# A different order for the opening of a recurrent-plus-experts kernel

### What does this kernel compute?

```python
xn = layernorm(x)                                    # (4, 256, 512)
u, gate = split(xn @ W_in.T)                         # 1024 channels each
u = silu(causal_conv4(u) + conv_b)
dt, B, C = split(u @ Wx.T, [32, 48])                 # each RMS-normed
delta = softplus(rmsnorm(dt) @ Wdt.T + dt_bias)
for t in range(256):                                 # state: (batch, 1024, 16)
    state = exp(delta[t] * A) * state + (delta[t] * u[t]) * B[t]
    y[t]  = sum_n state * C[t]
s = ((y + u * D) * silu(gate)) @ W_out.T
selected = argmax(softmax(xn @ gate_w.T + gate_b))   # one of 8 experts
f = xn @ expert_w[selected].T + expert_b[selected]
out = x + s * silu(f)
```

### What was edited?

In the prologue, tiles 2 and 3 are transposed into the idle `dA0` banks behind the last input projection, and tiles 4 and 5 (`mp`, `dA1`) with the first two router tiles between the norm matmul and the delta projection, where the first gate tile stood. The first gate tile moves to the end of step 0, the second to step 1, and their copies to steps 1 and 2. U 2 and U 3 swap banks, and the second half of the first delta projection goes to `wp` instead of `yp`, so that the router tiles, which lie in `yp`, wait for the convolutions instead of for the softplus. The second half of the first softplus has its PSUM readers ahead of the first decay factors. `dA0` is cleared in the prologue after its tiles were copied. Tile 7 is normed behind the first scan and ahead of the products of step 0.

```diff
@@ -121,14 +121,15 @@
     at[-1] = [("LN", 0), ("LN", 1), ("LF", 0), ("LF", 1), ("T", 0), ("T", 1), ("TA", 0), ("TA", 1),
               ("LN", 2), ("LN", 3), ("LF", 2), ("LF", 3),
               ("U", 0), ("UA", 0), ("UC", 0), ("U", 1), ("UA", 1), ("UC", 1), ("SU", 0),
-              ("U", 2), ("UA", 2), ("UC", 2), ("SU", 1), ("U", 3), ("UA", 3), ("UC", 3), ("SU", 2), ("SU", 3),
-              ("LN", 4), ("LN", 5), ("LF", 4), ("LF", 5), ("X", 0), ("XS", 0), ("XM", 0), ("XR", 0), ("G", 0, 0),
-              ("XP", 0), ("GA", 0, 0), ("XN", 0), ("LN", 6), ("LN", 7), ("LF", 6),
+              ("U", 2), ("UA", 2), ("UC", 2), ("SU", 1), ("U", 3), ("UA", 3), ("UC", 3), ("T", 2), ("T", 3), ("SU", 2),
+              ("TA", 2), ("TA", 3), ("SU", 3),
+              ("LN", 4), ("LN", 5), ("LF", 4), ("LF", 5), ("X", 0), ("XS", 0), ("XM", 0), ("XR", 0),
+              ("T", 4), ("T", 5), ("LG", 0), ("LG", 1),
+              ("XP", 0), ("TA", 4), ("TA", 5), ("XN", 0), ("LN", 6), ("LN", 7), ("LF", 6), ("CL", 0),
               ("D", 0), ("BB", 0), ("DX", 0), ("DP", 0), ("DW", 0), ("DM", 0)]
-    at[0] = [("T", 2), ("TA", 2), ("T", 3), ("LG", 0), ("LG", 1), ("LF", 7), ("TA", 3), ("G", 0, 1), ("T", 4), ("TA", 4), ("GA", 0, 1), ("T", 5), ("TA", 5),
-             ("LG", 2), ("T", 6), ("TA", 6), ("T", 7), ("TA", 7), ("LG", 3), ("LG", 4)]
-    at[1] = [("LG", 5)]
-    at[2] = [("LG", 6), ("LG", 7)]
+    at[0] = [("T", 6), ("TA", 6), ("LG", 2), ("LG", 3), ("LG", 4), ("LG", 5), ("LG", 6), ("T", 7), ("TA", 7), ("G", 0, 0)]
+    at[1] = [("GA", 0, 0), ("LG", 7), ("G", 0, 1)]
+    at[2] = [("GA", 0, 1)]
     for i in range(UNITS):
         put(CH * (i + 1) + SUM - 1 + Y_AFTER, "Y", i)
     for p in range(PAIRS):
@@ -199,7 +200,7 @@
 PE_KINDS = ("T", "U", "X", "XM", "D", "G", "RT", "XT", "E", "B", "O", "OP")
 JOBS = [t for t in ORDER if t[0] in PE_KINDS]
 
-SPARE_BANKS = {("U", 2): "wp", ("U", 3): "yp"}
+SPARE_BANKS = {("U", 2): "yp", ("U", 3): "wp", ("T", 2): "dA0 low", ("T", 3): "dA0 high", ("T", 5): "dA1 low"}
 WARM = (3, 1)
 
 BANK, BEFORE_IN_BANK, _had = {}, {}, [None, None]
@@ -354,7 +355,8 @@
 
         def bank(task):
             if task in SPARE_BANKS:
-                return {"wp": wp, "yp": yp}[SPARE_BANKS[task]]
+                return {"wp": wp, "yp": yp, "dA0 low": dA[0][:, 0:2 * STEPS], "dA0 high": dA[0][:, 2 * STEPS:4 * STEPS],
+                        "dA1 low": dA[1][:, 0:2 * STEPS]}[SPARE_BANKS[task]]
             return mp[BANK[task]]
 
         def pair(ring, p, size):
@@ -622,11 +624,15 @@
                 nc.scalar.activation(ud[:, i % 2, :], ur[:, i % R_U, :], ACT.Copy,
                                      scale=ch[:, j, V_D:V_D + 1]).then_inc(ud_done, 1)
 
-            def softplus_half(h, m, abs_done, relu_done, exp_done, log_done):
+            def softplus_in(h, m, abs_done, relu_done):
 
                 s = spx[:, h * STEPS:(h + 1) * STEPS]
                 nc.scalar.activation(s, m, ACT.Abs, bias=ch[:, h, V_DTB:V_DTB + 1]).then_inc(abs_done, 1)
                 nc.scalar.activation(dl[:, h, :], m, ACT.Relu, bias=ch[:, h, V_DTB:V_DTB + 1]).then_inc(relu_done, 1)
+
+            def softplus_out(h, abs_done, exp_done, log_done):
+
+                s = spx[:, h * STEPS:(h + 1) * STEPS]
                 act.wait_ge(abs_done, 1)
                 nc.scalar.activation(s, s, ACT.Exp, scale=-1.0).then_inc(exp_done, 1)
                 act.wait_ge(exp_done, 1)
@@ -635,12 +641,14 @@
             def softplus_first_half():
 
                 act.wait_ge(dt_half, 1)
-                softplus_half(0, bank(("D", 0))[:, 0:STEPS], abs_half, relu_half, exp_half, log_half)
+                softplus_in(0, bank(("D", 0))[:, 0:STEPS], abs_half, relu_half)
+                softplus_out(0, abs_half, exp_half, log_half)
+                act.wait_ge(filled["D"], 1)
+                softplus_in(1, wp[:, 0:STEPS], spx_done, freed["D"])
 
             def softplus_second_half():
 
-                act.wait_ge(filled["D"], 1)
-                softplus_half(1, yp[:, 0:STEPS], spx_done, freed["D"], spe_done, spl_done)
+                softplus_out(1, spx_done, spe_done, spl_done)
 
             def table(name):
 
@@ -785,9 +793,9 @@
                 dve.wait_ge(chain, links[0])
 
             nc.vector.memset(xr[:, 0, :], 0.0).then_inc(zeroed, 1)
-            for s in range(2):
-                last = nc.vector.memset(dA[s][:, 0:CW].rearrange("p (n t) -> p n t", n=NC)[:, :, 0:1], 0.0)
-            last.then_inc(cleared, 1)
+            def clear(s):
+
+                nc.vector.memset(dA[s][:, :].rearrange("p (n t) -> p n t", n=NC)[:, :, 0:1], 0.0).then_inc(cleared, 1)
 
             def product(q):
 
@@ -910,13 +918,13 @@
                 dve.wait_ge(b_spread, 1)
                 nc.vector.tensor_copy(bb[:, 0:CW], dA[1][:, :]).then_inc(b_copied, 1)
                 dve.wait_ge(b_copied, 1)
-                nc.vector.memset(dA[1][:, :].rearrange("p (n t) -> p n t", n=NC)[:, :, 0:1], 0.0).then_inc(cleared, 1)
+                clear(1)
 
             def first_w(unit, delta, done):
 
                 dve.wait_ge(delta, 1)
                 dve.wait_ge(silu_u, 1)
-                dve.wait_ge(freed["U"], 3)
+                dve.wait_ge(freed["D"], 1)
                 nc.vector.tensor_tensor(wp[:, unit * STEPS:(unit + 1) * STEPS], dl[:, unit, :], ur[:, unit, :],
                                         ALU.mult).then_inc(done, 1)
 
@@ -926,6 +934,7 @@
                         product(0)
                     scan(q)
                     if q == 0:
+                        normalise(TT - 1)
                         product(1)
                         first_w(1, delta_done, wp_done)
                     if q + 2 < CHUNKS and not pooled(q + 2):
@@ -940,6 +949,9 @@
                         layernorm(t[1])
                     if t[0] == "LF":
                         normalise(t[1])
+                    if t[0] == "CL":
+                        dve.wait_ge(freed["T"], 4)
+                        clear(0)
                     if t[0] == "BB":
                         copy_first_b()
                     if t[0] == "UC":
@@ -1050,7 +1062,7 @@
                 for t in tasks:
                     if t[0] == "BB":
 
-                        pe.wait_ge(cleared, 1)
+                        pe.wait_ge(freed["T"], 6)
                         for n in range(NC):
                             row = cst[0:SSM, C_ID + RANK + n:C_ID + RANK + n + 1].broadcast_to([SSM, P])
                             last = mm(dA[1][:, n * STEPS:(n + 1) * STEPS], row, nt[:, :], True, True)
@@ -1106,7 +1118,7 @@
                             if p == 0 and h:
                                 last.then_inc(dt_half, 1)
                                 pe.wait_ge(freed["U"], BP)
-                                m = yp[:, :]
+                                m = wp[:, :]
                             o = m[:, 0:STEPS] if p == 0 else m[:, h * STEPS:(h + 1) * STEPS]
                             last = mm(o, wdt[:, j * P:(j + 1) * P], nt[0:RANK, :], True, True)
                     if t[0] == "G":
@@ -1122,7 +1134,7 @@
                         tt = t[1]
                         if n == 0:
                             pe.wait_ge(l_gw, 16)
-                            pe.wait_ge(freed["D"], 1)
+                            pe.wait_ge(freed["U"], 3)
                         pe.wait_ge(freed["T"], tt + 1)
                         for k in range(KT):
                             last = mm(logits[:, tt * EXPERTS:(tt + 1) * EXPERTS], xnt[:, k, tt * P:(tt + 1) * P], gw[:, k, :],
```

### What did one profiled run look like?

The page is one execution under the profiler, slowest core; times in us unless marked ns, Lnnn a source line. Parts: engine busy times, 40 slices in busy tenths (PEclk is TensorE's granted clock), DMA queues, the critical chain, the costliest instruction groups (busy, mean ns, idle before and its releaser), DMA issues. The chain is left out here.

```text
span 564.6 us, 7033 instructions
## 1 busy us (share of the span) xinstructions
PE 457.1 (81%) x2192; PEld 333.6 (59%) x2192; DVE 489.0 (87%) x466; ACT 362.1 (64%) x798; POOL 440.4 (78%) x229
## 2 busy tenths in 40 slices
PE   6889998989949799998988588888684665776884
PEld 5646865655726467665656475766564564664752
DVE  4776799899975988999989899998899997799982
ACT  2453729767947645877886776776957765876540
POOL 2025629999955729899967999999679999999991
PEclk9986698989988989999987799999998695878999
DMA  8538302455423983254207610011004412000011
GB/s 283 218 120 348 114 0 75 173 205 219 147 98 115 375 321 121 75 205 154 91 19 254 214 39 19 1 56 39 1 21 148 151 42 73 16 2 19 2 56 38
DMA packets 21333, 65.86 MB, mean 117 GB/s; under 512 B 2768, under 2 KB 3024, under 8 KB 19120
## 3 DMA queue, kind: packets, MB, share of 16 engines
q1 hardware_dynamic: 18192, 56.50, 28.2%
q0 software_dynamic: 2256, 8.13, 4.0%
q10 hardware_dynamic: 848, 0.79, 0.4%
HBM read 53.22 MB, written 12.19 MB: 116 GB/s over the span
## 5 line engine op out<-in xcount | busy, mean ns | idle before, releaser
L510 POOL TENSOR_TENSOR st<-st,cb 128x1024 f32<-128x1024 f32 x128 | 299.7, 2357 | 66.9 <-DVE st L816 54.7
L816 DVE TENSOR_TENSOR_SCAN st<-dA,st 128x1024 f32<-128x1024 f32 x128 | 290.1, 2275 | 17.7 <-ACT dA L612 13.3
L612 ACT ACTIVATE dA<-dl,ch 128x255 f32<-128x255 f32 x512 | 212.6, 465 | 38.3 <-DVE st L816 37.2
L1018 PE MATMUL yp<-cst,st 128*128 128x128 f32 x1024 | 145.6, 299 | 17.8 <-POOL st L510 17.8
L1018 PEld LDWEIGHTS yp<-cst,st 128*128 128x128 f32 x1024 | 131.4, 156 | 30.2 <-POOL st L510 23.0
L805 DVE TENSOR_TENSOR st<-wp,bb 128x1024 f32<-128x1024 f32 x97 | 116.0, 1196 | 3.4 <-issue 3.1
L501 POOL TENSOR_TENSOR st<-wsb,bb 128x1024 f32<-128x1024 f32 x31 | 73.1, 2358 | 4.7 <-PE yp L1018 4.7
L1015 PE MATMUL mp<-wg,xnt 128*128 128x512 f32 x128 | 64.2, 649 | 5.3 <-DVE ur L840 2.5
L1015 PE MATMUL mp<-shared,yd 128*128 128x256 f32 (+1 forms) x224 | 60.3, 421 | 7.3 <-ACT yd L722 3.5
L1015 PE MATMUL mp<-shared,xgt 128*128 128x512 f32 x120 | 56.6, 617 | 4.6 <-DMA ebr<-in_exp_b 3.8
L1015 PE MATMUL mp<-xnt,wu 128*128 128x256 f32 x224 | 54.1, 399 | 1.1 <-ACT dl L757 1.1
(11 more groups left out here) (121 smaller groups left out, 414.0 us busy)
## 6 DMA issues: line engine op xcount, KB each, us to landing
shared<-in_exp_w SPq DMA_DIRECT2D x15, 1024.0 KB, 5.1
cb<-bc_by_state SPq DMA_DIRECT2D x16, 512.0 KB, 5.7
bb<-bc_by_state SPq DMA_DIRECT2D x15, 512.0 KB, 4.7
tokens_by_expert<-xr POOLq DMA_DIRECT2D x1, 3840.0 KB, 13.1
xg<-tokens_by_expert SPq DMA_DIRECT2D x15, 256.0 KB, 5.2
ebr<-in_exp_b SPq DMA_DIRECT2D x15, 256.0 KB, 6.4
expert_rows<-yr SPq DMA_DIRECT2D x15, 256.0 KB, 2.1
shared<-in_x SPq DMA_DIRECT2D x8, 256.0 KB, 8.1
```

The source lines that it names most:

```text
L510: nc.gpsimd.tensor_tensor(st[:, q % R_STATE, :], st[:, q % R_STATE, :], cb[:, c * CW:(c + 1) * CW], ALU.mult).then_inc(cm_done, 1)
L612: last = nc.scalar.activation(dA[q % 2][:, n * STEPS + 1:(n + 1) * STEPS], dl[:, i % R_DELTA, 1:STEPS], ACT.Exp, scale=ch[:, j, at:at + 1])
L816: nc.vector.tensor_tensor_scan(st[:, q % R_STATE, :], dA[q % 2][:, :], st[:, q % R_STATE, :], 0.0, ALU.mult, ALU.add).then_inc(scan_done, 1)
L1018: return nc.tensor.matmul(o, src, ident, is_transpose=True, start=start, stop=stop, skip_group_check=True)
```

### What were the times without the change?

| | |
|---|---|
| median of 3 executions | 567.64 us (566.0 to 568.18) |
| profiled execution, time / span | 566.43 / 564.6 us |
| TensorE busy | 457.1 us (81%) |
| VectorE (DVE) busy | 489.0 us (87%) |
| ScalarE (ACT) busy | 362.1 us (64%) |
| GpSimd (POOL) busy | 440.4 us (78%) |
| mean granted TensorE clock | 0.902 |

### Faster or slower?

The edit saved 0.82% of the run time.

The changed kernel takes 563.24 us (median of 4 executions, 561.98 to 563.3) against 567.91 us before (4 executions, 566.0 to 568.54): 4.67 us less, a ratio of 0.9918 with a 95% interval of 0.989 to 0.9946. The profiled execution took 561.98 us, with a span of 560.2 us. The kernel before does not give the same median everywhere: fifteen later executions of it on one chip gave 565.75 us (564.08 to 567.46), and the one execution of the changed kernel there (562.85 us) is 2.9 us shorter than that. So the gain is some 3 to 5 us.

A forecast was written before the change was run, and what follows sets the result against it. The prediction took one chain, not an engine's throughput, to bound the opening, with VectorE the resource later. Gains of 7.7 us less about 1 gave about 6.7 us net: 561.0 us, between 557.0 and 565.5.

The forecast's parts named there:

- The idle 6.21 us goes, since the factors are ready before the second scan ends: Ahead of the third scan: VectorE's 6.21 us wait for ScalarE's decay factors goes, with two transposes left in step 0.
- The delta projection follows the norm at once, and the first scan gains 1.5 us: In the prologue: with the gate tile gone, the projection follows the norm, taking about 1.5 us from the first scan's start.
- About 1 us is given back to the late gate tiles: In steps 1 and 2: gate tiles still cost TensorE time, their copies precede chunk 3 and 4 factors; about 1 us lost.
- TensorE may take part of the lead from 60 to 80 us: From 60 to 80 us: TensorE, busy 19.48 of 20.00 us, may lose part of the lead; no separate size given.
- The sum: Over the opening: gains of 7.7 us, against them about 1 us, giving about 6.7 us net.
- the first term: In the prologue: the delta projection directly after the norm brings the first scan forward by about 1.5 us.
- the second: Ahead of the third scan: VectorE's idle 6.21 us waiting for decay factors goes.

### Why was the prediction right, and where a term of it was not?

The main cause of the 4.67 us (567.91 to 563.24, ratio 0.9918) is what stood ahead of the third scan's decay factors: a gate tile with its copy, and transposed tiles behind it. In the old order VectorE idled 6.21 us for these factors (6.41 us in a second profile). In the new order that wait is gone, and the third scan starts at 51.54 instead of 58.31. The lines of the old kernel show that the copies themselves were the smaller part of it:

```profile
45.68 6.38 PE L1015 MATMUL mp<-wg,xnt 128*128 128x512 f32 x8
...
52.53 0.60 ACT L673 ACTIVATE xnt<-mp 128x512 f32<-128x512 f32 x1 [7.38 <-PE mp L1018]
...
56.61 1.66 ACT L612 ACTIVATE dA<-dl,ch 128x255 f32<-128x255 f32 x4
```

TensorE worked 6.38 us on the gate tile (granted clock 0.50 until 51.1 us); the next transposition stood behind it, and ScalarE idled 7.38 us for that. Then came the gate copy and three more transpose copies, and only at 56.61 the factors.

Two runs show the cause from both sides. With that gate tile and its copy moved one step later in the old kernel, and nothing else touched, the time fell by 3.17 us (562.58 against 565.75 us, ratio 0.9929, 0.9905 to 0.9954), which cannot be told from the whole change. With the whole change, but the copy of its first gate tile back in step 0, nothing measurable was left in ten executions (565.15 us, ratio 0.9991, 0.9968 to 1.0014), and the third scan waited 4.12 us again, and 4.14 us in a second profile. It need not be a gate copy: with the first gate tile put back into the prologue, no gate copy stood ahead of these factors, and the third scan still waited 3.62 us, because the copy of the last transposed tile stood there and waited for 11.95 us of router matmuls.

Point by point:

- *The idle 6.21 us goes, since the factors are ready before the second scan ends.* Right in size, and narrowly. From the second to the third scan it was 58.31 - 48.70 = 9.61 us and is 51.54 - 48.23 = 3.31 us, which is 6.3 us less. But the factors were done at 51.19 (49.53 plus 1.66), 0.69 us after the second scan had ended, and only the product that VectorE makes between the two scans (50.42 to 51.61) hid that: ScalarE had idled 6.35 us for the last transposed tile behind the router matmuls. Factors 0.4 us later would have shown as a wait; that they did not was in part luck.
- *The delta projection follows the norm at once, and the first scan gains 1.5 us.* The first half happened (34.24 instead of 35.81); the second did not (41.94 instead of 42.13). This is the step that failed. The 1.5 us were read from one execution in which TensorE's granted clock was 0.58 from 30 to 34 us, so that the gate tile ahead of the projection took 5.40 us; the prediction took this for the cost of the order. In another execution of the same old kernel it took 3.70 us, the projection waited for nothing but the norm (34.70), and the first scan was at 40.98. The order of work had cost next to nothing there. In the new order the half clock (granted 0.50 from 36 to 40 us) meets the matmuls that spread the first B: 3.41 us instead of 1.99, and VectorE can copy them only when they end. In all four profiles with the new prologue they took 3.41 to 3.78 us, and the first scan started between 41.89 and 44.09; in the three profiles whose prologue has the gate tile at full clock they took 1.99 us, and it started between 40.50 and 40.98. So in every profile at hand the new prologue made the first scan later, not earlier, than the old one at full clock. A run with the gate tile back ahead of the projection was no slower (562.1 us, ratio 0.9913).
- *About 1 us is given back to the late gate tiles.* The mechanism is right in part, the size too small. The fourth scan waited 3.68 us for its factors behind the copy of the late gate tile and the next softplus, and the lead fell from 6.77 us at the third scan to 4.07 at the fourth. With only the gate tile of the old kernel moved, no gate copy stood ahead of these factors, and the scan waited 2.78 us all the same, behind that softplus. The reason was not foreseen: forty router matmuls of 8 columns, at half clock, took 8.54 us ahead of the last transposed tile, of that gate tile and of the next projection. The next steps took 0.9 us back.
- *TensorE may take part of the lead from 60 to 80 us.* It did not; it worked 17.82 of 20.00 us there at full clock (19.48 at 0.80 before). From the fourth scan to the sixth the lead grew, from 4.07 to 4.99 us, and it grew also when the second profile of either kernel is taken. That it reached the end in full (5.01 us at the last scan) is shown by one pair of profiles; with the second ones it is between 0.96 and 3.71 us there, so how much of it arrives is open.
- *The sum.* Forecast were 7.7 us less about 1. Measured are 0.2 for the first term and 6.3 for the second, 6.77 us of lead with the small change between the first two scans, and 1.8 us given back by the sixth scan. So 6.7 us were forecast where the lead at the sixth scan was 4.99: the first term accounts for 1.3 us of the difference, the larger give-back for 0.8, and 0.4 went the other way. The 561.0 us were 2.2 us too low. Against the fifteen later executions of the old kernel (565.75 us) the gain would be nearer 3 us than the 6.7 of the sum, so that the measured time lies in the range owes something to the range's width.

On the half clock the Trainium skill bears, in the page "TensorE: Matmul & The Clock Gate", section "Part 1: The HAM clock gate": it says that the gate's phase is free-running and not reset by the start of a kernel, so that one and the same kernel has another number of slow matmuls from run to run. The traces agree as far as they go: in the old kernel one profile has a half clock from 30.6 to 34.1 us and the other has none there. They also show a bent by program: with the new prologue it began at 35.7, 35.2, 33.2 and 35.1 us in four profiles, and the long one at 40.9, 42.2 and 40.1 us in three profiles of the old prologue. With the first gate tile back ahead of the projection in the new prologue it began at 38.2 us; that is one profile, and what in the new prologue brings the half clock on earlier is not shown.

Open stays what the slow clock adds to the old wait. Every profile has the half clock in step 0, so none shows this wait without it. The gate tile took 6.38 us there and 3.70 us at full clock in the prologue; from these two rows, an estimate is that some 2.7 of the 6.21 us are the clock's and would go with it.

Open stays too how the gain divides between the moved gate tile and the rest. With only the gate tile moved, VectorE waited 3.52 us for the router's logits and the lead at the sixth scan was 2.81 us; the whole change had 4.99 us there. Against the second profile of the old kernel, in which the prologue met no half clock either, the two are 1.23 and 3.41 us. That the router tiles are done earlier seems to be worth about 2 us at that point, but the two kernels' times do not tell them apart.

### What carries over to other kernels?

Where engines run their tasks in order, look for the task that stands ahead of the critical one and waits itself: moving one gate tile and its copy a step later took away 6 us of idle time ahead of the third scan, and rebuilding the whole opening gave no more time that could be measured. Then ask why that task waits: here it was not the copy of 0.6 us but 6.38 us of matmuls on another engine. Before a gap on TensorE goes into a sum, look at its granted clock in that stretch, and at a second execution: a gap that the half clock made is not gained by another order. And when work is moved out of the way, ask what it will stand ahead of in its new place; here the wait came back one scan later with 3.68 us.

### What was not expected of the hardware?

Small two-input operations of VectorE lasted until a GpSimd operation that was running beside them had ended. In the changed kernel a 128x64 comparison of the router ended with GpSimd's multiply; with one gate tile moved, it ran while GpSimd worked on nothing and took a tenth. From the two timelines, the changed kernel first:

```profile
61.08 2.36 POOL L512 TENSOR_TENSOR st<-st,cb 128x1024 f32<-128x1024 f32 x1
61.30 2.22 DVE L869 TENSOR_TENSOR fg<-fg 128x64 f32<-128x64 f32 x1
```

```profile
61.90 1.27 POOL L553 TENSOR_TENSOR wsb<-dl,ur 128x512 f32<-128x512 f32 x1
...
63.44 0.22 DVE L861 TENSOR_TENSOR fg<-fg 128x64 f32<-128x64 f32 x1
```

The Trainium skill, page "SBUF — State Buffer", section "SBUF: two separate sides", says that VectorE with two SBUF inputs and a GpSimd operation that reads SBUF lock a shared pair of ports against each other for the whole instruction. The traces agree: 61.30 + 2.22 = 63.52, right after 61.08 + 2.36 = 63.44. With the gate tile back in the prologue the same comparison took 1.20 us and ended at 62.61, right after a GpSimd operation that ended at 62.52.

The second: TensorE's clock was at its lower level of 1.2 GHz (granted 0.50) from 35.7 to 52.7 us of the changed kernel while the engine was recorded busy for all of 36 to 52 us. Before it fell, the engine had done sixteen matmuls of 8 columns, stood idle for 0.92 us, done the four short matmuls of the delta projection and begun the spread of B; during it came forty more of 8 columns, and then those of 512 columns of a gate tile before it rose.
